# Splitting the fill of two score banks 3 to 1 between ScalarE and VectorE in a cross-attention kernel, with part of the last pair's work placed elsewhere

## The edit

ScalarE fills one bank of the first score tile and both of the second, VectorE the other bank of the first. From cycle 18 of the last pair on, VectorE fills all four banks and ScalarE none. In the last pair the eight conversions of `w1` on ScalarE and the four of `w0` on VectorE are in other cycles. VectorE no longer sums four slots of block 30; GpSimd adds them, and tile 12 of blocks 28, 29 and 30 goes to TensorE's sums.

```diff
-BY_VECTOR = {QB * PAIRS - 2: (2, 3, 4, 5), QB * PAIRS - 1: (5, 6, 7, 8)}
-BY_TENSOR = {QB * PAIRS - 1: (11, 12)}
+BY_VECTOR = {QB * PAIRS - 1: (5, 6, 7, 8)}
+BY_TENSOR = {b: (12,) for b in range(QB * PAIRS - QB, QB * PAIRS - 1)} | {QB * PAIRS - 1: (11, 12)}
+W1_AT = {17: (0, 1, 2), 18: (3, 4, 5), 21: (6,), 22: (7,)}
+W0_AT = {18: 0, 19: 1, 21: 2, 22: 3}
+ALL_BY_VECTOR = CYCLES * (PAIRS - 1) + 18
+def seeds_until(step):
+    k, odd = divmod(step, 2)
+    if k < ALL_BY_VECTOR:
+        return k + 1, 2 * k + 1 + odd
+    return ALL_BY_VECTOR + 2 * (k - ALL_BY_VECTOR) + 1 + odd, 2 * ALL_BY_VECTOR
 ...
 # ScalarE
-                act.activation(ps_s[0][:, :, :], shift[qb % 2][:, :, :], ACT.Copy).then_inc(seeded[0], 1)
+                if CYCLES * n + c >= ALL_BY_VECTOR:
+                    return
+                for s in (2 * c, 2 * c + 1):
+                    qb, kt = s // KT, s % KT
 ...
+                        act.wait_ge(p_made, STEPS * n + s + 1)
 ...
+                    heads = slice(0, 2) if s % 2 else slice(1, 2)
+                    act.activation(ps_s[s % S_BUFS][:, heads, :], shift[qb % 2][:, heads, :], ACT.Copy).then_inc(seeded_a, 1)
-                    if last and 6 <= c < 6 + FK:
+                    for k in W1_AT.get(c, ()) if last else ():
 ...
 # VectorE
-                if b == QB * PAIRS - 1:
-                    dve.wait_ge(sums_p, sums_until(b))
 ...
-                dve.tensor_copy(ps_s[1][:, :, :], shift[qb % 2][:, :, :]).then_inc(seeded[1], 1)
+                alone = CYCLES * n + c >= ALL_BY_VECTOR
+                for s in (2 * c, 2 * c + 1) if alone else (2 * c,):
 ...
+                        dve.wait_ge(p_made, STEPS * n + s + 1)
 ...
+                    heads = slice(0, 2) if alone else slice(0, 1)
+                    dve.tensor_copy(ps_s[s % S_BUFS][:, heads, :], shift[qb % 2][:, heads, :]).then_inc(seeded_v, 1)
-                    if last and c == C_AT[0]:
-                        add_four(n, u, 2)
-                    if last and c == 18:
-                        split_small_weights()
+                    if last and c in W0_AT:
+                        split_small_weights(W0_AT[c])
 ...
 # TensorE
-                pe.wait_ge(seeded[s % S_BUFS], CYCLES * n + s // 2 + 1)
+                by_vector, by_scalar = seeds_until(STEPS * n + s)
+                pe.wait_ge(seeded_v, by_vector)
+                pe.wait_ge(seeded_a, by_scalar)
```

More of the change, by code:

```diff
@@ L154, in sums_of @@
 def sums_of(b):
-    order = [kt for kt in range(KT) if kt not in BY_VECTOR.get(b, ()) + BY_TENSOR.get(b, ())]
-    return order + ["D"] if b in BY_VECTOR and b < QB * PAIRS - 1 else order
+    return [kt for kt in range(KT) if kt not in BY_VECTOR.get(b, ()) + BY_TENSOR.get(b, ())]
 def sums_until(b):
@@ L172, in sums_job @@
     return next(y for at in plan for y, job in at["spare"] if job == ("L", dn, qb))
-def steps_of_bank(r, b):
-    return (KT * b + 1 - r) // 2
+def seeds_until(step):
[3 more added lines that the diff above has]
+    return ALL_BY_VECTOR + 2 * (k - ALL_BY_VECTOR) + 1 + odd, 2 * ALL_BY_VECTOR
 def plan_chain():
@@ L379, in xattn_ffn_kernel @@
         shift_stored, shift_set = sem("shift_stored"), [sem(f"shift_set{qb}") for qb in range(QB)]
-        seeded = [sem(f"seeded{r}") for r in range(S_BUFS)]
+        seeded_v, seeded_a = sem("seeded_v"), sem("seeded_a")
         mx_made, row_made = sem("mx_made"), sem("row_made")
@@ L521, in spread_shift @@
                 if b >= 2:
-                    for r in range(S_BUFS):
-                        sp.wait_ge(seeded[r], steps_of_bank(r, b - 1))
+                    by_vector, by_scalar = seeds_until(KT * (b - 1) - 1)
+                    sp.wait_ge(seeded_v, by_vector)
+                    sp.wait_ge(seeded_a, by_scalar)
                 sp.dma_start(shift[qb % 2][:, :, :], m_dram[n, qb].unsqueeze(0).broadcast_to([P, 2, QW])).then_inc(shift_set[qb], 16)
@@ L681, in add @@
                 kt = sums_of(b)[i]
[L682 to L687, removed]
+                gp.wait_ge(p_made, S_BUFS + STEPS * n + KT * qb + kt + 1)
+                term = prob[:, slot(u, KT * qb + kt), :, :]
                 gp.wait_ge(sums_p, sums_until(b) + i - 1)
@@ L871, in scale_block_0, with seed @@
                                    scale=y0rs[r][:, t:t + 1]).then_inc(y0_scaled, 1)
[L873 to L881, removed]
-                act.activation(ps_s[0][:, :, :], shift[qb % 2][:, :, :], ACT.Copy).then_inc(seeded[0], 1)
+            def seed(n, c):
+                if CYCLES * n + c >= ALL_BY_VECTOR:
+                    return
+                for s in (2 * c, 2 * c + 1):
+                    qb, kt = s // KT, s % KT
+                    if kt < 2:
+                        act.wait_ge(shift_set[qb], 16 * (n + 1))
+                    if n or c:
+                        act.wait_ge(p_made, STEPS * n + s + 1)
+                    elif s == 0:
+                        act.wait_ge(x_free, HEAD_X)
+                    else:
+                        act.wait_ge(vh_free, 2 * KT)
+                    heads = slice(0, 2) if s % 2 else slice(1, 2)
+                    act.activation(ps_s[s % S_BUFS][:, heads, :], shift[qb % 2][:, heads, :], ACT.Copy).then_inc(seeded_a, 1)
             def body(pair, plan, first, last):
@@ L897, in body @@
                             b = blocks(m, old // KT)
-                            if old % KT in BY_VECTOR.get(b, ()):
-                                act.wait_ge(sums_d, 2 * list(BY_VECTOR).index(b) + 2)
-                            elif old % KT in BY_TENSOR.get(b, ()):
+                            if old % KT in BY_TENSOR.get(b, ()):
                                 act.wait_ge(y_job_made, y_count(sums_job(plan, m - n, old // KT), pair) + 1)
@@ L906, in body @@
                     if c < CYCLES - 1:
-                        seed(n, 2 * c + 2)
+                        seed(n, c + 1)
                     elif not last:
@@ L924, in body @@
                         act.dma_start(xres[:, :, :], x[0].rearrange("(t p) d -> p t d", p=P)).then_inc(ld_res, 16)
-                    if last and 6 <= c < 6 + FK:
+                    for k in W1_AT.get(c, ()) if last else ():
                         act.wait_ge(ld_raw, 48)
-                        act.activation(w1[c - 6][:, :], k1raw[:, c - 6, :], ACT.Identity, bias=minus_one[:, :], scale=2.0).then_inc(w1_made, 1)
+                        act.activation(w1[k][:, :], k1raw[:, k, :], ACT.Identity, bias=minus_one[:, :], scale=2.0).then_inc(w1_made, 1)
                     if last and c in (19, 20):
@@ L1152, in attn_block_0, with split_small_weights, seed @@
                 got.then_inc(y0_var, 1)
[L1154 to L1172, removed]
-                dve.tensor_copy(ps_s[1][:, :, :], shift[qb % 2][:, :, :]).then_inc(seeded[1], 1)
+            def split_small_weights(q):
+                if q == 0:
+                    dve.wait_ge(ld_raw, 48)
+                    dve.wait_ge(ld_g, 48)
+                    dve.wait_ge(pv_done, RING + STEPS * (PAIRS - 1))
+                    dve.tensor_scalar(s2x8[:, :], scol[:, 2:3], 8.0, None, ALU.mult).then_inc(s2_made, 1)
+                cols = slice(q * DIM, (q + 1) * DIM)
+                dve.tensor_tensor(w0[:, :, cols], k0raw[:, 0:DC, cols], k0raw[:, DC:2 * DC, cols], ALU.subtract).then_inc(w0_made, 1)
+            def seed(n, c):
+                alone = CYCLES * n + c >= ALL_BY_VECTOR
+                for s in (2 * c, 2 * c + 1) if alone else (2 * c,):
+                    qb, kt = s // KT, s % KT
+                    if kt < 2:
+                        dve.wait_ge(shift_set[qb], 16 * (n + 1))
+                    if n or c:
+                        dve.wait_ge(p_made, STEPS * n + s + 1)
+                    else:
+                        dve.wait_ge(x_free, HEAD_X)
+                    heads = slice(0, 2) if alone else slice(0, 1)
+                    dve.tensor_copy(ps_s[s % S_BUFS][:, heads, :], shift[qb % 2][:, heads, :]).then_inc(seeded_v, 1)
             def body(pair, plan, first, last):
@@ L1177, in body @@
                 if first:
-                    seed(0, 1)
+                    seed(0, 0)
                 for c in range(CYCLES):
@@ L1189, in body @@
                     if c < CYCLES - 1:
-                        seed(n, 2 * c + 3)
+                        seed(n, c + 1)
                     elif not last:
-                        seed(n + 1, 1)
-                    if last and c == C_AT[0]:
-                        add_four(n, u, 2)
+                        seed(n + 1, 0)
                     for j, i in plan[c]["C"]:
@@ L1275, in tail @@
                 if start:
-                    dve.wait_ge(sums_d, 4)
+                    dve.wait_ge(sums_d, 2)
                 for j in range(2, 8):
@@ L1493, in last_sums @@
                 pe.wait_ge(sums_p, sums_until(b + 1))
-                pe.wait_ge(sums_d, 4)
+                pe.wait_ge(sums_d, 2)
```

## The computation

```python
x = x + xattn(layernorm(x), ctx)      # x 2048x256, ctx 1601x192, 16 heads of 64
x = x + ffn(layernorm(x))             # three layers with weights of +1 and -1
# in xattn, for every head:
sim  = (q * s) @ (k * s).T            # 2048 queries x 1602 keys (one null key)
attn = softmax(sim)                   # subtracts the largest score of each query
out  = attn @ v
```

## Baseline

| quantity | value |
|---|---|
| median of 3 runs (lowest, highest) | 1356.48 us (1355.51, 1357.03) |
| profiled execution, its own time | 1355.39 us |
| its span | 1353.6 us |
| TensorE busy | 1308.8 us, 97% |
| GpSimd busy | 956.1 us, 71% |
| VectorE busy | 916.3 us, 68% |
| ScalarE busy | 824.3 us, 61% |
| GpSimd busy in the stretch 565 to 685 us | 113.68 of 120 us |
| ScalarE copy of 128x1024 (L882), of 128x512 (L795) | 1.03 us, 0.60 us |
| VectorE copy of 128x1024 (L1173) | 1.22 us |
| VectorE sum of four slots of block 30 (L1107, two instructions) | 7.29 us, from 1056.32 us |
| TensorE waits for ScalarE's fill, whole kernel | 6.1 us in 9 waits, longest 1.9 us |
| TensorE waits for VectorE's fill, whole kernel | 2.8 us in 1 wait |
| TensorE waits for ScalarE's row and sum copies (L1411, L1425) | 4.4 us in 8, 2.8 us in 7 |

### Its profile

One profiled execution on the slowest core, in us unless ns is written; L12 is line 12 of the kernel. 1 busy time (PEld: TensorE's weight loads), 2 busy tenths in 40 slices (PEclk: granted clock), 3 DMA queues, 4 the chain that ended last, 5 costly groups with the idle time before them and its releaser, 6 DMA issues.

```text
span 1353.6 us, 19529 instructions
## 1 busy us (share of the span) xinstructions
PE 1308.8 (97%) x7292; PEld 683.6 (51%) x7292; DVE 916.3 (68%) x1078; ACT 824.3 (61%) x984; POOL 956.1 (71%) x480
## 2 busy tenths in 40 slices
PE   7989999999999999999999999999999879999998
PEld 3334444444444444444444444444444538787876
DVE  5457777777777777787778777877787555454432
ACT  3336767766767676677677666767789373324142
POOL 0008989999999999999999999999999471010100
PEclk9999999999999999999999999999999999999999
DMA  5241011110211121012012111201331220210000
GB/s 160 72 142 46 32 33 61 36 33 32 81 32 32 33 72 32 33 39 66 32 32 65 32 33 43 77 25 40 114 103 38 88 79 9 94 50 29 0 16 16
DMA packets 59731, 70.54 MB, mean 52 GB/s; under 512 B 14321, under 2 KB 42036, under 8 KB 59636
## 3 DMA queue, kind: packets, MB, share of 16 engines
q1 hardware_dynamic: 53780, 64.17, 15.1%
q10 hardware_dynamic: 5856, 5.11, 1.2%
HBM read 51.57 MB, written 17.69 MB: 51 GB/s over the span
## 4 chain that ended last, share of the span: by engine, by line
PE 87%; DVE 6%; ACT 3%; issue 2%; DMA 1%; SPq 0%; DVEq 0%; ACTq 0%
PE ps_o L1486 26%; PE ps_s L1473 19%; PE ps_x L1345 11%; PE ps_x L1580 7%; PE ps_s L1580 4%; PE ps_o L1403 4%; PE ps_s L1552 3%; DVE mxh L1073 3%; PE ps_s L1330 2%; PE ps_o L1392 2%; PE ps_o L1394 2%; PE ps_s L1332 2%; PE ps_x L1350 1%; PE ps_o L1425 1%; PE ps_x L1362 1%
## 5 line engine op out<-in xcount | busy, mean ns | idle before, releaser
L690 POOL TENSOR_TENSOR acc<-acc,prob 128x1024 f32<-128x1024 f32 x342 | 813.0, 2377 | 64.8 <-ACT prob L904 16.3
L1073 DVE TENSOR_REDUCE mxh<-ps_x 128x2 f32<-128x1024 f32 x374 | 457.5, 1223 | 200.3 <-PE ps_x L1345 194.2
L904 ACT ACTIVATE prob<-ps_s,keybias 128x1024 f32<-128x1024 f32 x416 | 441.0, 1111 | 186.9 <-PE ps_s L1473 186.7
L1486 PE MATMUL ps_o<-prob,vp 128*64 128x512 f32 x1664 | 405.2, 608 | 0.0
L1173 DVE COPY ps_s<-shift 128x1024 f32<-128x1024 f32 x208 | 253.5, 1219 | 35.2 <-ACT prob L904 24.0
L882 ACT ACTIVATE ps_s<-shift 128x1024 f32<-128x1024 f32 x208 | 213.7, 1028 | 0.6 <-DMA shift<-m_scratch 0.6
L1345 PE MATMUL ps_x<-kh,qh 64*128 64x512 f32 x748 | 185.1, 491 | 3.9 <-DVE mxh L1073 1.6
L1486 PEld LDWEIGHTS ps_o<-prob,vp 128*64 128x64 f32 x1664 | 101.4, 136 | 171.3 <-issue 158.4
L1473 PE MATMUL ps_s<-qh,kh 64*128 64x512 f32 x832 | 167.7, 398 | 8.9 <-ACT ps_s L882 6.1
L1345 PEld LDWEIGHTS ps_x<-kh,qh 64*128 64x128 f32 x748 | 69.7, 183 | 199.4 <-DVE mxh L1073 124.5
L1473 PE MATMUL ps_s<-ql,kh 64*128 64x512 f32 x832 | 164.8, 390 | 0.0
(11 more groups left out here) (160 smaller groups left out, 1185.6 us busy)
## 6 DMA issues: line engine op xcount, KB each, us to landing
shift<-m_scratch SPq DMA_DIRECT2D x32, 512.0 KB, 3.7
rb<-r_scratch SPq DMA_DIRECT2D x64, 128.0 KB, 2.9
o_scratch<-o_sb SPq DMA_DIRECT2D x32, 256.0 KB, 2.1
otb<-o_scratch SPq DMA_DIRECT2D x4, 2048.0 KB, 7.9
v_scratch<-vsb SPq DMA_DIRECT2D x13, 512.0 KB, 3.2
vp<-v_scratch SPq DMA_DIRECT2D x8, 832.0 KB, 5.4
xs<-in_x SPq DMA_DIRECT2D x4, 512.0 KB, 6.7
xres<-in_x ACTq DMA_DIRECT2D x1, 2048.0 KB, 8.9
```

Source lines behind the costliest of these rows:

```text
L690: gp.tensor_tensor(a, so_far, term, ALU.add).then_inc(sums_p, 1)
L904: act.activation(prob[:, slot(u, s), :, :], ps_s[s % S_BUFS][:, :, :], ACT.Exp, bias=keybias[:, kt:kt + 1], scale=SCALE).then_inc(p_made, 1)
L1073: dve.reduce_max(mxh[:, :, i // MXF, i % MXF], ps[:, :, 0:MXW], AX.X).then_inc(x_free, 1)
L1486: last = pe.matmul(ps_o[qb % 2][rows(g), :], vp[u][:, kt, rows(g)], prob[:, slot(u, s), g, :], start=(kt == 0), stop=(kt == KT - 1))
```

## Measured

The edit hardly moved the run time (-0.37%).

The changed kernel took 1350.13 us (median of 5 runs, 1349.0 to 1352.55) against 1355.51 us before (5 runs, 1353.84 to 1357.03). The ratio is 0.9963, with a 95% interval of 0.9948 to 0.9977. The profiled execution took 1349.0 us, its span is 1347.2 us. It is the fastest of the five, and so lies 6.4 us under the profiled execution before, where the medians differ by 5.4 us.

What follows compares the result with a forecast made beforehand. The prediction took TensorE to bound the pairs, with a short wait for VectorE in each plain cycle. Its terms, -1.5 + 4 + 1 - 2.5 + 1 = +2 us, were shaded to +0.7: 1357.2 us, range 1350 to 1361.5.

Steps and rivals of the forecast that it cites:

- while TensorE was busy or waiting for something else: Last pair: the dropped VectorE sum of block 30, 7.29 us, ran during such times and is worth nothing directly.
- the plain cycle gains nothing: Plain cycles: VectorE waits for TensorE by a hair before the reduction, so a shorter fill frees nearly nothing.
- strongest rival: Plain cycles: fill stretched TensorE's hand-over to VectorE, 0.05 us in about 150; 7 us faster, about 1349 (faster by over 0.2%: 0.28).
- The small gains: Cycles with an extra VectorE operation: at most a few hundredths of a microsecond each, in all about 1.5 us gained.
- ScalarE's added load: Cycles with maxima turning and a sum: 0.5 us more makes ScalarE's copy 0.25 to 0.35 us late; fifteen cost about 4 us.
- TensorE's extra sums: Sums of tile 12 moved to TensorE: cost about 1 us.
- Early fills by VectorE: End of the last pair: they remove some 2.5 us of the 6.1 us of waits for ScalarE's fills.
- Their queue behind the normalisation of block 0: End of last pair: both fills queue behind VectorE's normalisation, which already cost a 2.8 us wait; about 1 us back.

## Looking back

### Why the prediction was wrong: the wait before the output projection

**The main cause.** The change made the kernel 5 us faster (0.9963 of the time, 0.9948 to 0.9977). Tile 12 of blocks 28 and 29, the first two query blocks of the last pair, went from GpSimd to TensorE, so that GpSimd had two additions fewer, 2.5 us each, in front of its normalisation of block 28. On that hang a store, a 2 MB load of 8 us and TensorE's first output projection, which had waited 3.9 us for the load and then ran at the lower clock level for a while (8.8 in place of 7.2 us). Cycles 17 and 18 of the last pair, which hold it, went from 26.75 to 21.4 us. Moving GpSimd's normalisation forward by six microseconds in the kernel before, with no work changed, gave 1353.1 us (0.9972), which shows this cause by itself.

**What kept the gain.** The wait had hidden other work, and its removal is not the whole account. The change to the sums alone, with the old fills, took the 5.6 us out of cycles 17 and 18 but gave 1353.67 us (0.9976), since cycles 19 to 24 grew from 29.5 to 32.6 us. Tile 12 moved alone, with VectorE's sum of block 30 kept, gave 0.9995, not to be told from before; the new fills and conversions alone, with the old sums, gave 0.9994. Both together gave 0.9951, as good as the changed kernel. So the new fills are worth nothing while the wait is there, and keep some 3 us once it is gone. In the changed kernel that is VectorE's filling alone from cycle 18 on: with ScalarE kept in to the end cycles 19 to 24 took 33.6 in place of 30.7 us, and the kernel 1352.95 us (0.9969). What the moved conversions of the weights had to do with it was not tried by itself.

**The step that failed: "while TensorE was busy or waiting for something else".** The forecast was +0.7 us, and the kernel moved 5.4 us the other way; the stated range, 1350 to 1361.5, holds the measured time by 0.13 us, which is luck, for no term of the sum has this gain. The prediction held that VectorE's sum of block 30, which the change drops, ran while TensorE was busy or waiting for something else. It took the 3.9 us wait under that sum for a wait on something that the change does not touch, and left it out. The trace names "issue" for it, which says only that nothing recorded released it. What it waited for was the load of `otb`, and the chain could have been read: the normalisation row of GpSimd at 1046.35, the store at 1047.65, the load at 1049.72 with 7.9 us to landing, TensorE at 1057.59. GpSimd was busy 113.7 of 120 us in the profile before, and the prediction had no term for what its two dropped additions bring forward. On an engine with 5% of idle time the last thing in a queue of 27.57 us of additions comes late.

**The forecast that the plain cycle gains nothing was right.** It said that a shorter fill frees nearly nothing where VectorE waits for TensorE anyway, and rested on 0.02 us: the reduction started 1.15 us after the fill, where an operation that waits for nothing starts after 1.13. The plain cycle is 4.19 us before and after. The prediction's strongest rival, that the hand-over from TensorE to VectorE was stretched by the fill for 7 us in all, gave a time near to the measured one (1349) by a mechanism that is not there. 130 cycles of pairs 2 to 6 gained 0.45 us together.

**The small gains had the right size.** Cycles with an extra VectorE operation (13 and 21) gained 0.1 us each, 1.4 us over the first seven pairs and nothing in the last; 1.5 us were forecast.

**ScalarE's added load was over-sized.** The forecast was 4 us, 0.25 to 0.35 us in each of fifteen cycles, two of every pair, in which TensorE waits for ScalarE's copies. Only cycle 22 lost anything, 0.18 us; cycle 9 lost nothing (5.74 us before and after). That is 1.3 us for 7 pairs, and this term is the second that failed. In cycle 9 the order of the two jobs differs, but why the half tile more costs nothing there was not tested.

**TensorE's extra sums** of tile 12 are 0.45 us of matmuls each; 1 us was forecast for the three together. Cycle 9 of the last pair grew by 0.44 and cycle 15 by 0.35 us; the third lies in cycle 22, where the waits do not let it be read.

**The end of the pair was read rightly in kind.** Early fills by VectorE were worth 2.5 us in the forecast and about 2.9 us in cycles 19 to 24 against the kernel in which ScalarE fills to the end (33.6 against 30.7 us; the whole 1352.95 against 1350.13 us). But they were worth this only with the wait before the projection gone. Their queue behind the normalisation of block 0 was put at 1 us. The longest wait grew from 2.8 to 4.6 us, and what the queue costs in all was found by spreading the normalisation over three cycles: 4.9 us of cycles 19 to 24, for 1346.55 us. Part of it was there before the change. The profile shows one reason why it grew when GpSimd came earlier: the multiplication and the addition in front of the fill end later when they meet GpSimd's work. VectorE's multiplication took 1.46 us before, 1.21 in the changed kernel and 2.61 with the sums changed alone. In all three a GpSimd addition was ending: it ended at 1088.82, 1079.36 and 1085.87, and the multiplication, started at 1088.45, 1079.29 and 1084.34, at 1089.91, 1080.50 and 1086.95, each time about 1.1 us later. The addition behind it took 2.18 us before and 3.27 us in the other two. So in the changed kernel the two took 0.8 us more than before, all of it in the addition. The Trainium skill ("SBUF — State Buffer", "SBUF: two separate sides") says that VectorE with two SBUF inputs and GpSimd share a pair of ports that whichever starts first holds for its whole instruction; these rows agree.

**What no term held.** Pair 7 was 0.5 us shorter in the profile. In its last cycle the kernel before waited for the load of the maxima, which runs beside the loads of the feed-forward weights. ScalarE, before:

```profile
977.45 1.03 ACT L882 ACTIVATE ps_s<-shift 128x1024 f32<-128x1024 f32 x1 [0.61 <-DMA shift<-m_scratch]
```

Over the profiled kernels this cycle took 4.2 to 5.8 us with the old fills and 4.2 us in all with the new ones, where ScalarE issues the weight load 1.05 us after the load of the maxima (969.01 and 970.06) and not 0.31 us after it (971.39 and 971.70). That this is the reason is read from the traces and was not tried alone. The first two cycles of the first pair, 1.6 us shorter in the profile, vary from execution to execution with the clock and are not counted.

### What to carry to other kernels

A wait that the profile can't name ("issue") is to be followed back before a change is costed: look for the load that lands when it ends, the store before that, and the engine whose queue the store stands behind. On a nearly full engine the place of one operation in its order can be worth more than its load: one normalisation moved forward by six microseconds gave as much as the whole change to the sums. And one wait removed shows the next: a VectorE sum hidden by the wait cost 1.1 us in the next cycle once the wait was gone, and 5 to 6 us of VectorE work in front of a fill held TensorE up for 4.6 in place of 2.8 us; the latter, cut in three pieces, gave the fastest kernel, 1346.55 us. Two changes that measure as nothing alone (0.9995 and 0.9994) can be worth 0.5% together, so a part of a change is not to be dropped on its own measurement.

### What was not expected of the hardware

- After 3.91 us without a matmul, TensorE's granted clock fell to 0.50 and stayed there for some 3 us of work, so that a wait of 3.91 us cost 5.6 us. After the 4.58 us wait of the changed kernel the clock was at 0.50 for the first 4.5 us of work, and matmuls of 0.40 us took 0.63 us. After a wait of 2.79 us in the kernel before they took 0.63 us too.
- At the start of the first pair waits of 1.6 to 1.9 and 1.4 us, with some matmuls between them, were enough for the same fall in some executions and not in others.
- VectorE's operation with two SBUF inputs of 128x1024 took 1.21 us where a GpSimd operation ended 0.07 us after its start and 2.61 us where one ended 1.53 us after it; it ended some 1.1 us behind the GpSimd operation each time. The second such operation took 2.18 to 3.39 us. GpSimd was held up as well: its addition of 2.38 us took 3.22 us when it began 0.21 us after VectorE's multiplication (1079.50 and 1079.29 in the changed kernel).
